# Turning the adjacency mask inside the first projection, and setting its diagonal inside the second: a two-layer graph-attention and expert network on one core

## The chip, the cores and the metric

One core of a Trainium2 chip runs the whole program in one launch. The metric is the device time in microseconds; the profile is of one execution, whose span runs from its first to its last instruction. PE is TensorE, DVE is VectorE, ACT is ScalarE, POOL is GpSimd, and SP is the engine that issues most DMAs. A trailing q (SPq) is an engine's own queue of instructions.

## The reference

```python
# N = 4096 nodes, 256 features, adj is 4096 x 4096 bool
x = x + elu(gat0(layernorm(x), adj))             # 4 heads of 64
x = x + moe0(layernorm(x))                       # 8 experts, top 2, hidden 1024
x = x + gat1(layernorm(x), adj | eye) + bias     # 8 heads of 32
x = x + moe1(layernorm(x)*gamma + beta)          # 8 experts, top 2, hidden 512
# gat: h = x @ W; e[i,j] = leaky_relu(e_src[i] + e_dst[j], 0.2), -inf where adj is 0
#      out = softmax(e) @ h
```

`e_src` and `e_dst` are each head's features times `a_src` and `a_dst`, two numbers for each node and head. A softmax of a leaky_relu of a sum needs only, for each pair of nodes, the sign of the sum; the kernel so compares instead of taking an exponential for every pair.

## The kernel before

The program is a row of blocks. A block is a program for each engine, with semaphores between them; at its end all engines meet, and nothing of the next block starts earlier. The blocks are: `constants`; `transpose_mask`; and then for each of the two layers `project`, (in the second layer `add_diagonal`,) the attention (`attention_split` in layer 0, `attention` in layer 1), `residual_gate` and `experts`.

**transpose_mask.** The attention wants the mask with the other node on the partitions. SP loads the 4096 x 4096 byte mask in 32 strips of 128 rows (512 KB each) into `rows`, four strips deep. PE takes pairs of bytes as f16 and turns a strip with 16 transposes into one of two PSUM buffers (`pt`); DVE shifts the bits left by 5 on the way to `blk` (L184), which holds two groups of four strips; ACT's queue stores a group (2 MB) to `mask_t` in DRAM (L196). Before DVE writes into a half of `blk` again, the store from it must have landed.

**project** (layer prefix `L0p`, `L1p`). 4096 tokens in 16 pairs of tiles (T = 16, a pair is 256 tokens), two pairs to an iteration of a hardware loop. For a pair: SP loads x (256 KB) into `XS`, which has room for two; DVE takes mean and variance (`BN_STATS`, `BN_AGGR`), ACT a square root, DVE the reciprocal and then the normalised rows `XN` (two TENSOR_SCALAR); PE turns `XN` (4 transposes), ACT copies the result to `XT`, PE multiplies by the weights (L338) and once more by the `e_src` columns (L340) so that the row vector of `e_src` comes out along the free axis; DVE copies h to `HB` and both scores to `SC`, ACT copies the row vector to `SR`. After the loop DVE takes the maximum of the whole of `HB` (L414), exponentials follow, and in 2H units (H heads, two scalings) DVE multiplies h by an exponential into `TM` (L438), ACT rounds it to f16 in `UV` (L376), and DVE stores what the rounding lost (L445).

**add_diagonal.** SP loads 16 pieces of `mask_t` (64 KB each), DVE ORs the diagonal in (L223), SP stores 16 pieces. The second layer's attention needs it; the first layer's mask must not depend on it.

**attention.** For each block of 1024 rows and each head, the row vector of `e_src` is loaded from DRAM (`s_rows`), broadcast to 128 partitions, into `SB`; ACT and DVE compare it with the other node's score, DVE ANDs it with the mask, PE multiplies.

**experts.** SP loads B1R, (gamma, beta,) and then for each of 8 experts W1 and W2, waiting for each pair before the next; a broadcast bias B2 of 1 MB goes out with expert 0's. DVE waits for B1R's transpose and for B2 before its first `place_part` (a copy of W1 into `WS`, L1241), and PE's first product waits for that.

## Time and profile before

| | us |
|---|---|
| median of 3 runs | 2934.71 (2927.9 to 2935.97) |
| the profiled execution, its own time | 2929.62 |
| its span | 2927.8 |
| TensorE's mean granted clock, share of full speed | 0.887 |

The profile's page cuts the span into 40 slices of 73 us and gives each engine's busy share in tenths: PE has 9 in most slices of the attentions and the expert stages, but 3, 4, 7 and 1 in the first four (mask and first projection) and 5, 6 and 0 in the three around the second projection. Busy shares over the span: PE 81%, DVE 67%, ACT 48%, POOL 14%. The block borders, read from the timeline: mask 16 to 116, first projection 116 to 286, first attention to 823, gate to 934, experts to 1485, second projection to 1662, diagonal to 1684, second attention to 2477, gate to 2579, experts to the end.

### The profile page before, as it was taken

Reading aid. Unit: us, or ns where it says so; the run is one execution under the profiler, and the core shown is the slowest. Engines: PE = TensorE matmul, PEld = TensorE weight load, DVE = VectorE, ACT = ScalarE, POOL = GpSimd, SP = SyncE. Lnnn points to the kernel's source line nnn. Section 1 sums busy time; section 2 is a strip of 40 time slices with the busy share of each in tenths; the row PEclk is TensorE's granted clock in tenths of the full one; section 3 lists DMA queues with packets and bytes.
Section 4 is the critical chain, followed back from the end, with each engine's and each line's share of the span. In section 5 each row is a group of like instructions: output and inputs, shape, how many; then the busy total and the mean of one; then the engine's idle time right before and its main releaser. Section 6 shows DMA issues by size and latency. Waiting matters only on the chain. (4 is left out here: it accounts for less than half of the span.)

```text
span 2927.8 us, 89179 instructions
## 1 busy us (share of the span) xinstructions
PE 2366.3 (81%) x35714; PEld 2220.5 (76%) x35714; DVE 1971.2 (67%) x3129; ACT 1418.5 (48%) x1646; POOL 409.4 (14%) x325
## 2 busy tenths in 40 slices
PE   3471999999953999999956089899899897668887
PEld 3340999999953999999944089899899897557776
DVE  2337889898965444444423789899899898544444
ACT  0123878787841222222212278788788785412232
POOL 1000000000031233333200000000000000036654
PEclk7675999999965999999977589999999998579999
DMA  7610120211043622222211030200201101353333
GB/s 271 220 40 23 67 75 18 76 35 64 11 152 101 212 38 38 38 38 39 30 40 30 29 103 25 83 25 25 82 25 54 54 18 55 122 167 63 60 62 44
DMA packets 131965, 201.29 MB, mean 69 GB/s; under 512 B 23036, under 2 KB 83676, under 8 KB 131292
## 3 DMA queue, kind: packets, MB, share of 16 engines
q1 hardware_dynamic: 87400, 140.42, 14.3%
q0 software_dynamic: 27648, 38.36, 7.8%
q10 hardware_dynamic: 16512, 16.78, 1.6%
q8 instruction: 295, 4.83, 0.7%
q14 instruction: 110, 0.90, 0.1%
HBM read 140.79 MB, written 54.73 MB: 67 GB/s over the span
## 5 line engine op out<-in xcount | busy, mean ns | idle before, releaser
L609 PE MATMUL L1a_po<-L_UV,L1a_M 128*128 128x132 f16 x8192 | 737.0, 223 | 124.4 <-DVE L1a_M L551 122.0
L609 PEld LDWEIGHTS L1a_po<-L_UV,L1a_M 128*128 128x128 fp8e4 x8192 | 725.3, 98 | 133.9 <-issue 131.5
L611 PE MATMUL L1a_po<-L_UV,L1a_MB 128*128 128x66 f16 x8192 | 734.8, 194 | 0.0
L611 PEld LDWEIGHTS L1a_po<-L_UV,L1a_MB 128*128 128x128 fp8e4 x8192 | 723.2, 98 | 0.0
L522 ACT ACTIVATE L1a_SS<-L1a_SB,L_BIGD 128x1024 fp8e4<-128x1024 f32 x512 | 572.9, 1151 | 121.6 <-DVE L1a_M L551 109.9
L773 PE MATMUL L0a_po<-L_UV,L0a_M 128*128 128x130 f16 x4096 | 508.9, 220 | 73.4 <-DVE L0a_M L708 73.4
L776 PE MATMUL L0a_po<-L_UV,L0a_M 128*128 128x65 f16 x8192 | 508.9, 196 | 0.2 <-issue 0.2
L776 PEld LDWEIGHTS L0a_po<-L_UV,L0a_M 128*128 128x128 fp8e4 x8192 | 508.6, 99 | 0.3 <-issue 0.3
L773 PEld LDWEIGHTS L0a_po<-L_UV,L0a_M 128*128 128x128 fp8e4 x4096 | 406.2, 99 | 74.2 <-issue 74.2
L674 ACT ACTIVATE L0a_SS<-L0a_SB,L_BIGD 128x1024 fp8e4<-128x1024 f32 x384 | 412.8, 1143 | 92.8 <-DVE L0a_M L708 92.7
L541 DVE TENSOR_SCALAR L1a_SS<-L1a_SB,L_NEGD 128x1024 uint8<-128x1024 f32 x512 | 384.4, 751 | 29.4 <-DMA L1a_SB<-L_s_rows 13.4
L551 DVE TENSOR_TENSOR L1a_M<-L1a_SS,L1a_MB 128x512 uint32<-128x512 uint32 x512 | 352.2, 689 | 8.6 <-DMA L1a_MB<-mask_t 5.8
L1217 ACT ACTIVATE L0e_GT<-L0e_HB 128x512 f32<-128x512 f32 x144 | 90.7, 630 | 416.8 <-DVE L0e_HB L1251 416.8
L1174 PEld LDWEIGHTS L0e_p<-L0e_XT,L0e_WS 128*128 128x128 f32 x2304 | 270.2, 193 | 13.6 <-DVE L0e_WS L1241 7.7
L1174 PE MATMUL L0e_p<-L0e_XT,L0e_WS 128*128 128x128 f32 x2304 | 270.8, 276 | 9.4 <-DVE L0e_WS L1241 9.4
L1185 PE MATMUL L0e_py<-L0e_W,L0e_GT 128*128 x1152 | 260.4, 379 | 0.0
L1185 PEld LDWEIGHTS L0e_py<-L0e_W,L0e_GT 128*128 128x128 f32 x1152 | 213.3, 190 | 26.1
L1130 POOL DMA_INDIRECT L1e_XS<-xn_rows,all_IDX x72 | 78.1, 1085 | 983.5 <-POOLq L69 961.9
L1251 DVE TENSOR_TENSOR L0e_HB<-L0e_p,L0e_B 128x512 f32<-128x512 f32 x144 | 99.6, 692 | 146.4 <-PE L0e_p L1174 145.6
L1174 PEld LDWEIGHTS L1e_p<-L1e_XT,L1e_WS 128*128 128x128 f32 x1152 | 136.5, 194 | 71.2 <-DVE L1e_WS L1241 68.6
L1174 PE MATMUL L1e_p<-L1e_XT,L1e_WS 128*128 128x128 f32 x1152 | 148.3, 283 | 44.7 <-issue 28.3
L706 DVE TENSOR_TENSOR L0a_M<-L0a_SS,L0a_MB 128x1024 uint32<-128x1024 uint32 x128 | 156.6, 1224 | 40.1 <-PE L0a_po L776 33.8
(314 smaller groups left out, 2701.6 us busy)
## 6 DMA issues: line engine op xcount, KB each, us to landing
mask_rows<-in_adj SPq DMA_DIRECT2D x32, 512.0 KB, 5.7
mask_t<-mask_blk ACTq DMA_DIRECT2D x8, 2048.0 KB, 16.3
L0a_MB<-mask_t SPq DMA_DIRECT2D x16, 1024.0 KB, 6.2
L0e_W<-in_L_ffn_W SPq DMA_DIRECT2D x16, 1024.0 KB, 7.2
L1a_SB<-L_s_rows SPq DMA_DIRECT2D x32, 512.0 KB, 3.7
L1a_MB<-mask_t SPq DMA_DIRECT2D x16, 1024.0 KB, 5.0
L0a_SB<-L_s_rows SPq DMA_DIRECT2D x16, 512.0 KB, 4.9
L1e_W<-in_L_ffn_W SPq DMA_DIRECT2D x16, 512.0 KB, 4.6
```

Source lines behind the costliest of these rows:

```text
L522: nc.scalar.activation(SS[:, u % NS, :].bitcast(F8).rearrange("p (i b) -> p b i", b=2)[:, 0, :], SB[:, h % NSB, :], ACT.Sigmoid, bias=BIGD ...
L541: nc.vector.tensor_scalar(SS[:, u % NS, :].rearrange("p (i b) -> p b i", b=2)[:, 1, :], SB[:, h % NSB, :], NEGD[:, 2 * t + 1, h:h + 1], fl ...
L551: nc.vector.tensor_tensor(M1[:, u % NM, :].bitcast(U32), SS[:, u % NS, :].bitcast(U32), MB[:, t, :].bitcast(U32), ALU.bitwise_and).then_in ...
L609: nc.tensor.matmul(o[:, 0:2 * W], m1[:, u % NM, q, bi, bj], uv, start=j == 0 and at == 0, stop=j == NT - 1, skip_group_check=True)
L611: last = nc.tensor.matmul(o[:, 2 * W:3 * W], mb[:, t, q, bi, bj], uv[:, W:2 * W], start=False, stop=j == NT - 1, skip_group_check=True)
L674: last = nc.scalar.activation(SS[:, q % NS, tt, :].bitcast(F8).rearrange("p (i b) -> p b i", b=2)[:, b, :], SB[:, h % NSB, :], ACT.Sigmoid ...
L706: nc.vector.tensor_tensor(M1[:, q % NM].bitcast(U32), SS[:, q % NS].bitcast(U32), mb, ALU.bitwise_and).then_inc(cut, 1)
L773: nc.tensor.matmul(sums[:, h % 2, a, bi, 0:2, :], m1[:, q % NM, tt, a, bi, bj], u, start=j == 0 and bi == 0, stop=j == NT - 1, skip_group_ ...
L776: last = nc.tensor.matmul(sums[:, h % 2, a, bi, 2, :], m0[:, q % NM, tt, a, bi, bj], v[:, part, :], start=False, stop=j == NT - 1 and part ...
L1174: last = nc.tensor.matmul(p1[:, (s * HV + v) % 2, q, :], WS[:, s % 2, c, h:h + P], XT[:, s % 2, c, :], start=c == 0, stop=c == KC - 1)
L1185: last = nc.tensor.matmul(py[:, s % 2, 0:DM], GT[:, s % 2, h, :], w, start=h == 0, stop=h == HT - 1)
L1251: nc.vector.tensor_tensor(HB[:, (s * HV + v) % 2], p1[:, (s * HV + v) % 2], bias, ALU.add).then_inc(biased, 1)
```

## The change

- `transpose_mask` and `add_diagonal` are gone as blocks. `project` takes them in: the first layer's with the mask, the second layer's with the diagonal.
- The loop of `project` is written out in 16 steps. x is loaded at once, in 8 DMAs of 512 KB, into `HB`, which is now the tensor `OUT` (the attention's output overwrites it later; rows of these views call it L_OUT). The statistics are read from it, ACT normalises it in place, and h is written over it.
- In each step PE turns pair i, multiplies pair i-1 and, in layer 0, turns ("flips") one strip of the mask in two halves of 8 transposes; DVE shifts the first half, ACT multiplies the second by 32 while copying it. The other 16 strips are done two to a unit of the 8 units after the loop.
- `e_src` no longer has a product of its own: the columns in `SC` are copied to `S2`, turned by PE, copied to `SR` by ACT and stored as 16 x H rows of 256; the attention gathers four such rows to a partition.
- The maximum of h is taken pair by pair into `MT`, and a short one after the loop.
- In layer 1 SP loads the diagonal's 16 pieces behind x and the bias, DVE ORs at step 4, SP stores them.
- In `experts`, expert 0's W1 and W2 go out first, then B1R (gamma, beta); B2 goes out with expert 1's; DVE waits for B2 only in its first `out_part`, and for B1R's transpose behind its first `place_part`.

```diff
 def project:
         @block.sync
-            with sp.Fori(0, T // 2) as i:
-                for k in range(2):
-                    wait_apart(sp, tally, normed, i * 2 + (k + 1))
-                    sp.dma_start(XS[:, k], xv[:, bass.ds(i * 2 + k, 1)]).then_inc(x_loaded[k], 16)
+            for g in range(8):
+                sp.dma_start(HB[:, 4 * g:4 * g + 4, :]..., xv[:, 2 * g:2 * g + 2]).then_inc(x_loaded[g], 16)
+                if g == 1:
+...
             if bias is not None:
                 sp.dma_start(BI[:], ...).then_inc(bias_loaded, 16)
+            if diagonal is not None:
+                for t in range(T):
+                    sp.dma_start(DG[:, t, :], mask_d[:, t, t * DW:(t + 1) * DW]).then_inc(d_loaded, 16)
+                sp.wait_ge(ored, 1)
+                for t in range(T):
+                    sp.dma_start(mask_d[:, t, t * DW:(t + 1) * DW], DG[:, t, :]).then_inc(d_stored, 16)
+            for s in range(strips):
+                if s >= A:
+                    sp.wait_ge(flipped, 2 * (s - A + 1))
+                sp.dma_start(rows[:, s % A, :], adj_v[s]).then_inc(rows_loaded[s % A], 16)
+            sp.wait_ge(s_out, 2)
+            sp.dma_start(s_rows, SR[:]...).then_inc(s_stored, 16)
         @block.tensor
+            def flip(step):
+                for m in halves(step):
+                    s = m // 2
+                    pe.wait_ge(rows_loaded[s % A], 16 * (s // A + 1))
+                    if m >= 2:
+                        pe.wait_ge(moved_act if m % 2 else moved_dve, m // 2)
...
+            for i in range(T):
+                turn(i)
+                if i:
+                    multiply(i - 1)
+                flip(i)
+            multiply(T - 1)
+            pe.wait_ge(s_ready, 1)
...
+            for n in range(NU):
+                flip(T + n)
         @block.scalar
+            def store(g):
+                act.wait_ge(moved_dve, A * (g + 1))
+                act.wait_ge(moved_act, A * (g + 1))
+                act.dma_start(mask_t[...], blk[:, g % 2]).then_inc(m_stored[g % 2], 16)
+            def move(step):
+                for m in halves(step):
+                    if m % 2:
+...
+                        act.wait_ge(flipped, m + 1)
+                        if g >= 2:
+                            act.wait_ge(m_stored[g % 2], 16 * (g // 2))
+                        nc.scalar.activation(blk[...], pm[:, 1].bitcast(U16), ACT.Copy, scale=float(1 << MASK_SHIFT)).then_inc(moved_act, 1)
+                        if a == 1 and g:
+                            store(g - 1)
+            for i in range(T):
+                if i + 2 < T:
+                    root(i + 2)
+                if i + 1 < T:
+                    norm(i + 1)
+                copy(i)
+                move(i)
         @block.vector
+            stat(0)
+            stat(1)
+            scale(0)
             if bias is not None:
                 dve.wait_ge(bias_loaded, 16)
+            for i in range(T):
+                if i + 2 < T:
+                    stat(i + 2)
+                if i + 1 < T:
+                    scale(i + 1)
+                if i:
+                    take(i - 1)
+                move(i)
+                if i == 4 and diagonal is not None:
+                    dve.wait_ge(d_loaded, 16 * T)
+                    nc.vector.tensor_tensor(DG..., DG..., eye..., ALU.bitwise_or).then_inc(ored, 1)
...
+            for n in range(1, NU):
+                rise(n)
+                move(T + n - 1)
                 low(n - 1)
 def attention:
-                    sp.dma_start(SB[:, h % NSB, :], s_rows[h:h + 1, bass.ds(ib * IB, IB)].broadcast_to([P, IB]))
+                    sp.dma_start(SB[:, h % NSB, :]..., sv[h:h + 1, bass.ds(ib * (IB // (2 * P)), IB // (2 * P)), :].broadcast_to(...))
 def experts:
         @block.vector
-            dve.wait_ge(b1_turned, 1)
-            nc.vector.tensor_copy(B1[:]..., py[:, 0, 0:E * HT]).then_inc(b1_copied, 1)
-            dve.wait_ge(b1_copied, 1)
-            dve.wait_ge(b2_loaded, 16)
...
             place_part(0)
+            dve.wait_ge(b1_turned, 1)
+            nc.vector.tensor_copy(B1[:]..., py[:, 0, 0:E * HT]).then_inc(b1_copied, 1)
```

On PE, in the first projection before, one iteration of the loop did two pairs, each product in two parts (ISA rows are waits; pt holds transposes, ph the product, pr the row vector).

```order
L330 MATMUL L0p_pt<-all_ident,L0p_XN 128x128 x4
L325 ISA
L327 ISA
L330 MATMUL L0p_pt<-all_ident,L0p_XN 128x128 x4
L333 ISA
L334 ISA
L335 ISA
L338 MATMUL L0p_ph<-L0p_WC,L0p_XT 128x264 x4
L340 MATMUL L0p_pr<-L0p_XT,L0p_WC 4x256 x2
```

The same place now: a step is a turn, the product of the pair before, and 16 transposes of the mask (pm, from `rows`).

```order
L264 MATMUL L0p_pt<-all_ident,L_OUT 128x128 x4
L273 MATMUL L0p_ph<-L0p_WC,L0p_XT 128x264 x4
L255 MATMUL L0p_pm<-all_ident,L0p_rows 128x128 x16
L264 MATMUL L0p_pt<-all_ident,L_OUT 128x128 x4
L273 MATMUL L0p_ph<-L0p_WC,L0p_XT 128x264 x4
L255 MATMUL L0p_pm<-all_ident,L0p_rows 128x128 x16
```

The turn of a pair moved ahead of the product of the one before it, the row-vector product is gone, and the mask's transposes stand behind each product.

On DVE, in the first projection now, a step is this (MT is the maximum by pairs, blk the mask's strip; before, this engine also had two TENSOR_SCALAR for a pair, L399 and L400, and no row of the mask).

```order
L385 BN_STATS L0p_ST<-L_OUT 128x6 x2
L390 BN_AGGR L0p_MV<-L0p_ST 128x2 x2
L397 RECIPROCAL L0p_RS<-L0p_SDEV 128x2
L398 SCALAR_TENSOR_TENSOR L0p_NB<-L0p_MV,L0p_RS 128x2
L404 COPY L_OUT<-L0p_ph 128x512
L407 COPY L0p_SC<-L0p_ph 128x16
L408 TENSOR_REDUCE L0p_MT<-L_OUT 128x1
L418 TENSOR_SCALAR L0p_blk<-L0p_pm 128x8x64
```

The normalising left DVE; a maximum and half a strip came to it.

On ACT, in the first projection now, two steps around a store of the mask (SDEV is the square root, L_OUT the normalising).

```order
L306 ACTIVATE L0p_SDEV<-L0p_MV,L0p_EPT 128x2
L311 ACTIVATE L_OUT<-L_OUT,L0p_NB,L0p_RS 128x256 x2
L319 COPY L0p_XT<-L0p_pt 128x512
L335 ACTIVATE L0p_blk<-L0p_pm 128x8x128
L325 DMA mask_t<-L0p_blk 2048x1x1024
L306 ACTIVATE L0p_SDEV<-L0p_MV,L0p_EPT 128x2
L311 ACTIVATE L_OUT<-L_OUT,L0p_NB,L0p_RS 128x256 x2
```

ACT took over the normalising and half of each strip, and stores a group behind the second strip of the next one.

## Rows read from the trace of the kernel before

**Rows 1.** Windows: us, busy (count) of each engine, granted clock, DMA share, GB/s.

```profile
16.00:116.00 100.00, 46.71 (x512) 42.85 (x512) 38.54 (x32) 0.00 (x0) 0.00 (x0) 0.72 0.96 336
...
131.00:236.00 105.00, 73.69 (x256) 45.91 (x256) 38.51 (x134) 29.14 (x54) 0.00 (x0) 0.77 0.12 35
...
298.00:823.00 525.00, 509.23 (x12288) 508.69 (x12288) 458.82 (x493) 411.08 (x382) 0.00 (x0) 0.98 0.13 44
```

**Rows 2.** Waits in the mask's stage: who for whom, us, times, longest.

```profile
DVE mask_blk L184 <- DMA mask_t<-mask_blk: 33.3, 3, 11.1
```

**Rows 3.** Groups of the mask's stage: the shift on DVE.

```profile
L184 DVE TENSOR_SCALAR mask_blk<-mask_pt 128x1024 uint32<-128x1024 uint32 x32 | 38.5, 1223 | 67.8 <-PE mask_pt L172 34.4 <-DMA mask_t<-mask_blk 33.3
```

**Rows 4.** Timeline of the mask's stage: start us, us; one strip's transposes.

```profile
33.98 1.06 PE L172 MATMUL mask_pt<-all_ident,mask_rows 128*128 128x128 f16 x16 [1.36 <-DVE mask_blk L184]
...
35.88 1.88 PE L172 MATMUL mask_pt<-all_ident,mask_rows 128*128 128x128 f16 x16 [0.84 <-DMA mask_rows<-in_adj]
```

**Rows 5.** The line of the mask's stores, L196 (2 MB each, 8 of them).

```profile
DMA to landing us min/median/max: 9.0/16.3/17.4
```

**Rows 6.** DMA issues: the row vectors of the first attention.

```profile
L0a_SB<-L_s_rows SPq DMA_DIRECT2D x16, 512.0 KB, 4.9
```

**Rows 7.** Groups of the first projection, by form.

```profile
L405 DVE COPY L0p_HB<-L0p_ph 128x512 f32 x16 | 11.1, 692 | 61.8 <-PE L0p_pr L340 61.8
...
L363 ACT COPY L0p_XT<-L0p_pt 128x512 f32<-128x512 f32 x16 | 9.4, 587 | 20.9 <-PE L0p_pt L330 20.9
...
L391 DVE BATCH_NORM_STATS2 L0p_ST<-L0p_XS 128x6 f32<-128x256 f32 x16 | 6.6, 415 | 8.6 <-DMA L0p_XS<-in_x 8.6
L399 DVE TENSOR_SCALAR L0p_XN<-L0p_XS,L0p_MV,L0p_RS 128x256 f32<-128x256 f32 x16 | 6.6, 414 | 2.2
```

**Rows 8.** Timeline: a turn and a product on PE in the first projection.

```profile
144.20 0.66 PE L330 MATMUL L0p_pt<-all_ident,L0p_XN 128*128 128x128 f32 x4 [4.27 <-DVE L0p_XN L400]
...
231.90 2.05 PE L338 MATMUL L0p_ph<-L0p_WC,L0p_XT 128*128 128x264 f32 x8
```

**Rows 9.** Timeline: normalising on ACT in the first gate.

```profile
846.77 2.08 ACT L937 ACTIVATE L0g_XR<-L0g_Y,L0g_NB,L0g_RS 128x256 f32<-128x256 f32 x4
```

**Rows 10.** Timeline: borders inside the first projection and behind it.

```profile
131.10 2.26 PE L330 MATMUL L0p_pt<-all_ident,L0p_XN 128*128 128x128 f32 x8 [3.15 <-DVE L0p_XN L400]
...
236.18 8.68 DVE L414 TENSOR_REDUCE L0p_MX<-L0p_HB 128x1 f32<-128x8192 f32 x1
...
247.91 2.29 DVE L438 TENSOR_TENSOR L0p_TM<-L0p_HB,L0p_EX 128x2048 f32<-128x2048 f32 x1
...
280.36 4.68 DVE L445 TENSOR_TENSOR L_UV<-L0p_TM,L_UV 128x2080 f16<-128x2080 f32 x2
...
286.49 0.36 SPq L655 DMA_DIRECT2D L0a_SB<-L_s_rows  x1
```

**Rows 11.** Timeline: borders of the second projection and of the diagonal.

```profile
1490.49 3.67 SPq L288 DMA_DIRECT2D L1p_AB<-in_L_gnn_a_dst  x8
...
1502.50 2.18 PE L330 MATMUL L1p_pt<-all_ident,L1p_XN 128*128 128x128 f32 x8 [3.17 <-DVE L1p_XN L400]
...
1608.81 8.68 DVE L414 TENSOR_REDUCE L1p_MX<-L1p_HB 128x1 f32<-128x8192 f32 x1
...
1663.03 7.47 SPq L213 DMA_DIRECT2D diag_d<-mask_t  x16
...
1684.24 1.75 SPq L494 DMA_DIRECT2D L1a_SB<-L_s_rows  x3
```

**Rows 12.** Timeline: both expert stages, expert 1's load and the first copy.

```profile
944.46 0.37 SPq L1118 DMA_DIRECT2D L0e_W<-in_L_ffn_W  x1
...
949.12 1.23 DVE L1241 COPY L0e_WS<-L0e_W 128x2048 f32 x1 [11.77 <-issue]
...
2587.65 0.37 SPq L1118 DMA_DIRECT2D L1e_W<-in_L_ffn_W  x1
...
2592.04 0.69 DVE L1241 COPY L1e_WS<-L1e_W 128x1024 f32 x1 [10.52 <-DMA L1e_B<-in_L_ffn_b]
```

More of the change, by code:

```diff
@@ L228, in project @@
-def project(nc, tally, tag, H, D, xv, w_rows, w_cols, a_src, a_dst, bias, ident, s_rows, UV, NEGD, BIGD, AL, BE):
+def project(nc, tag, H, D, xv, w_rows, w_cols, a_src, a_dst, bias, ident, s_rows, UV, NEGD, BIGD, AL, BE, HB, mask=None, diagonal=None):
     D1 = D + 1
     C = DM + 2 * H
+    NU = 2 * H
+    A = 4
+    HALF = T // 2
+    strips = NT if mask is not None else 0
     with ExitStack() as ctx:
@@ L272, in project, with halves @@
         n_w = KC + 2 * H
+        def halves(step):
+            a, b = (step, step + 1) if step < T else (T + (step - T) * (strips - T) // NU, T + (step - T + 1) * (strips - T) // NU)
+            return range(2 * a, 2 * b) if strips else ()
         @block.sync
@@ L347, in _, with root, norm @@
-            act.sem_inc(row_out, 2)
+            def root(i):
+                act.wait_ge(stats, i + 1)
+                nc.scalar.activation(SD[:, i % 2, :], MV[:, i % 2, :, 1], ACT.Sqrt, bias=EPT[:, 0:1]).then_inc(std, 1)
+            def norm(i):
+                act.wait_ge(scaled, i + 1)
+                for b in range(2):
+                    last = nc.scalar.activation(HB[:, 2 * i + b, :], HB[:, 2 * i + b, :], ACT.Identity, bias=NB[:, i % 2, b:b + 1],
+                                                scale=RS[:, i % 2, b:b + 1])
+                last.then_inc(normed, 1)
@@ L372, in _ @@
             nc.scalar.activation(BE[:], Z[:, 3], ACT.Exp).then_inc(exps, 1)
-            for n in range(2 * H):
+            for n in range(NU):
                 h, g = divmod(n, 2)
-                act.wait_ge(scaled, n + 1)
+                act.wait_ge(risen, n + 1)
                 nc.scalar.copy(UV[:, h, :, 2 * g, :], TM[:, n % 2]).then_inc(hi_done, 1)
+                move(T + n)
+            if strips:
+                store(strips // A - 1)
+                for k in range(2):
+                    act.wait_ge(m_stored[k], 16 * (strips // A // 2))
@@ new lines, in move @@
+            def move(step):
+                for m in halves(step):
+                    if m % 2 == 0:
+                        s = m // 2
+                        g, a = divmod(s, A)
+                        dve.wait_ge(flipped, m + 1)
+                        if g >= 2:
+                            dve.wait_ge(m_stored[g % 2], 16 * (g // 2))
+                        nc.vector.tensor_scalar(blk[:, g % 2, 0:HALF, 2 * P * a:2 * P * (a + 1)].bitcast(U32), pm[:, 0].bitcast(U32),
+                                                MASK_SHIFT, None, ALU.logical_shift_left).then_inc(moved_dve, 1)
@@ L443, in low @@
                 dve.wait_ge(hi_done, n + 1)
[L444 removed]
+                dve.wait_ge(risen, n + 1)
                 ch.link(nc.vector.tensor_tensor(UV[:, h, :, 2 * g + 1, :], TM[:, n % 2], UV[:, h, :, 2 * g, :], ALU.subtract))
[L447 to L449 removed]
+            rise(0)
+            for n in range(1, NU):
+                rise(n)
+                move(T + n - 1)
                 low(n - 1)
[L451 removed]
+            move(T + NU - 1)
+            low(NU - 1)
 def attention(nc, tally, tag, H, D, IB, s_rows, mask_t, UV, NEGD, BIGD, AL, BE, OUT):
@@ L1111, in _ @@
         def _(sp):
-            sp.dma_start(B1R[:], b1.rearrange("e (h p) -> (e h) p", p=P)).then_inc(b1_loaded, 16)
-            if affine:
-                for m, v in enumerate((gamma, beta)):
-                    for c in range(KC):
-                        sp.dma_start(GB[:, m, c, :], v[c * P:(c + 1) * P].rearrange("(p o) -> p o", o=1)).then_inc(gb_loaded, 16)
             for e in range(E):
@@ L1120, in _ @@
                 if e == 0:
+                    sp.dma_start(B1R[:], b1.rearrange("e (h p) -> (e h) p", p=P)).then_inc(b1_loaded, 16)
+                    if affine:
+                        for m, v in enumerate((gamma, beta)):
+                            for c in range(KC):
+                                sp.dma_start(GB[:, m, c, :], v[c * P:(c + 1) * P].rearrange("(p o) -> p o", o=1)).then_inc(gb_loaded, 16)
+                if e == 1:
                     sp.dma_start(B2[:].rearrange("p e d -> p (e d)"),
```

316 lines of the change are left out of this document (132 added, 184 removed).

## The prediction

> **What bounds the kernel now.** I read the granted clock first, then the page's 40 slices for the stretches in which PE is not near 9 tenths, then windows at the blocks' borders, and inside the slow stretches the groups, the waits and the timeline. In the attention PE is busy 509 of 525 us at clock 0.98 [rows 1]; nothing of this change can speed that up. The two stretches to look at are those before it. The mask's 100 us have every engine half idle, but the DMA engines at 0.96 and 336 GB/s [rows 1]: the stage is bound by moving 33.6 MB (16.8 in, 16.8 out), and DVE's 33.3 us of waiting for stores [rows 2] are what that looks like from an engine. The projection's 105 us of loop have the opposite picture: DMA at 0.12, PE 74 us busy, DVE 39, ACT 29 [rows 1], so no engine is full and the time is latency, one after another inside an iteration. Then DVE alone works from 236.2 to 285.0 (280.36 + 4.68) [rows 10]. The two stages want different resources and a block border keeps them apart. The second projection has the same form and ends in 21.2 us, 1663.0 to 1684.2 [rows 11], for the diagonal.
>
> **The change, part by part.** All sums go against the profiled execution's own 2929.6 us (span 2927.8), which lies 5 us under the median.
>
> *Layer 0, head.* The mask's stage starts at 16 and PE's first turn in the projection came 15 us after its block's start (116 to 131.1 [rows 1, 10]). Now the projection starts at 16, so its first turn comes at 31. But SP issues six of the eight x loads only behind the small AB loads, some 8 us in, and the mask's first strip behind them: 3.1 + 0.5 MB at 336 GB/s [rows 1] are 10.8 us, with 2 us of latency (an estimate) strip 0 is there at 37. PE is in order, so its wait for strip 0 holds the second turn too: 6 us lost, counted in.
>
> *Layer 0, the 16 steps.* PE: turn 0.66, product 2.05 [rows 8], 16 transposes of the mask 1.06 [rows 4], 3.8 us; with 0.5 for three handovers 4.3. DVE: two statistics 0.83, copy of h 0.69 [rows 7], a sixteenth of the 8.68 us maximum 0.54 [rows 10], half a strip 0.61 [rows 3], and some 0.9 for the small ones, 3.6. ACT: normalising 1.04 (2.08 for four [rows 9]), copy of XT 0.59 [rows 7], half a strip, 1024 elements, under twice the 512-element copy, 1.17 [rows 7], square root 0.3: 3.1. PE is slowest. With some steps at the low clock I take 4.5. That is 15 x 4.5 = 67.5 behind the first flip (37 + 1.9 = 39): 106.5, and 3 for the last product and copy, 109.5. The table load that stood in each iteration goes too; it lay beside other work.
>
> The normalising is the place where a rule speaks against the change. Two tiles of it took DVE 0.83 us (2 x 0.414 [rows 7]), and take ACT 1.04 [rows 9], so it got dearer by 0.21. The Trainium skill (ScalarE: Activation LUTs, Rules for kernel authors) says of adds and multiplications: use VectorE, not ScalarE. The trace agrees on the price of one; by the rule the kernel would lose 32 x 0.21 = 6.7 us over both layers if ACT set the step. By the sums above DVE would stand at 4.4 with it and be the slowest, and ACT has 1.2 us of room, so I count the move as no loss; if ACT did set the step, the sum would be 6.7 worse.
>
> *Layer 0, to the first unit.* Before: 236.18 to 247.91, 11.7 us, 8.68 of them the maximum [rows 10]. The maximum goes, two short operations come (0.5): 3.5, so 113. `e_src`'s transposes and copies lie beside it; the product L340 that made it is gone from the loop.
>
> *Layer 0, the eight units.* Before: 247.91 to 285.04, 4.64 each [rows 10]. Each now has two strips: on DVE two halves, 1.2 us. pm has one buffer for each engine, so PE can't turn DVE's half of the second strip before DVE has moved that of the first: 8 transposes and handovers between them, 0.9. 6.8 x 8 = 54. Behind a strip that opens a group is a wait for the store of two groups earlier. That store is issued behind the second strip of the group before; in the units that leaves one unit and one rise, 6.8 + 2.4 = 9.2 us. The stores took 9.0 to 17.4 us [rows 5], the median 16.3 with the DMA engines full. Here the units want 4.2 MB in 13.6 us, 309 GB/s, so less than full but not by much. I take 12, so three waits of 3 us: 54 + 9, to 176. DVE's rise and low stand behind that wait, which is why it costs.
>
> *Layer 0, end.* The last store is issued at the end and must land: 9.0 [rows 5] (the one at the end ran alone), 0.6 of issue, and 1.45 to the next block as now (285.04 to 286.49 [rows 10]): **187 against 286.5, 99.5 us less.** All of the DMA is 37.8 MB, 112 us at 336 GB/s from about 20: it would be done at 132 and does not bound the whole.
>
> *Layer 1.* No mask; PE 2.7 + 0.5 = 3.2, DVE 3.6 - 0.6 = 3.0 a step; I take 3.4. The bias is now issued behind all of x, and DVE waits for it ahead of its first step. AB's loads ended at 1494.2 (1490.49 + 3.67 [rows 11]), now 0.3 later; 3.1 MB behind them at 336 GB/s are 9.4, with latency the bias is there at 1506, and the second turn at 1508.5, where the first was at 1502.5. 15 x 3.4 = 51, 2.4 for the OR (2048 words, twice the shift's 1.22 [rows 3]), 3 for the last pair: 1565 against 1608.8, 44 less. The maximum: 8.2 less. The diagonal's 32 DMAs lie behind x's loads in SP's queue and beside the steps, nobody waits for them but the OR, and its stores end long before the block: 20 of the 21.2 us gap go, 1 stays for the border. **72 less.** If the cover were gone, the 20 would be back.
>
> *Experts.* SP issued expert 1's weights, behind its wait for expert 0's, at 944.46 and 2587.65; DVE's first copy began at 949.12 and 2592.04, 4.7 and 4.4 later, both for the 1 MB B2 [rows 12]. That goes. Small DMAs ahead of the weights (1 and 5, at 0.46 each by AB's 3.67 for 8 [rows 11]) give 0.5 and 2.3; 1 back for B1R, gamma and beta, which now land behind the weights. **11 less.** B2 lands behind expert 1's weights, well before the first `out_part`.
>
> *Attention.* Row vectors come as four runs of 1 KB instead of one of 4 KB per partition. A load landed in 4.9 us [rows 6] and has a head's time, 525/16 = 32.8 us [rows 1], so it hides: 0. At the stage's start it doesn't; 0 to 2 us each, within the range.
>
> Sum: 2929.6 - 99.5 - 72 - 11 = 2747. The median lies above that execution; I say **2750**.
>
> **Rivals.**
> 1. *Overlap is better than that*: steps at 3.9 and 3.1, no waits for stores: 9 + 5 + 9 = 23 less, 2727. For it: the engines' sums; against it: every handover in the trace leaves a gap. 0.13.
> 2. *The stores set the pace*: they land in 16.3 as in the mask's stage. In the steps the room is 3 x 4.5 = 13.5, two waits of 2.8; in the units three of 7.1 instead of 3: 18 more, 2768. For it: DMA near full; against it: the reads stop when their four buffers are full, and then the store has the engines alone. 0.15.
> 3. *PE stays at the low clock*: 1.88 for the mask's 16 transposes against 1.06 [rows 4], with everything twice as long a step is 7.8 and 5.9: 50 + 37 more, 2837; half of the steps so, 2794. For it: 0.72 and 0.77 granted in these stages now, with PE idle for about 4 us (4.27 [rows 8]) in every iteration before the turn. Against it: the new loop has no such gap, and a slow PE is a full PE. 0.12.
> 4. *The change does not overlap*: PE, in order, waits for a strip in each step and the projection waits with it. Then only the shorter loop, the maximum, layer 1 and the experts count: 52 + 72 + 11 less, 2795. Against it: four strips are loaded ahead and one needs 3.1 us of DMA (1.05 MB), less than a step. 0.05.
> 5. *Slower*: the gathers of row vectors outlast the head they are hidden behind. A first-layer load would have to take over 32.8 us, and each us above it costs 16; to eat 182 us it must land in 44, nine times the 4.9 it takes now [rows 6, 1]. I know of no row that suggests it. 0.02.
>
> The forecast itself, 2735 to 2765, has 0.5; 0.03 is for faster ends of another size.
>
> **Numbers.** About 0.3% (9 us) is what a measurement of this kernel can tell from no change. Only case 5 is slower; all others are far outside that. Range 2712 to 2800: it holds the forecast, rivals 1, 2 and 4 and rival 3 up to half of its steps. Faster 0.97, same 0.01, slower 0.02.
>
> **What would show it.** The first `L0a_SB` issue near 187, the first `L1a_SB` load 172 us before its old place. PE's turns 4.5 us apart in layer 0, 3.4 in layer 1. The granted clock above 0.9 in the steps. The mask's stores landing in about 12. DVE waiting about 3 us for them, three times, in the units. In layer 1 DVE waiting for `L1p_BI` until about 1506 on the old scale. The first W copy of each expert stage directly behind expert 0's weights. The forecast is wrong if PE's turns are over 6 us apart, if the waits for stores add up to over 20 us, or if the attention's 525 us change by more than 3.

## The result and the profile after

The changed kernel takes 2784.67 us (2775.76 to 2795.12, 4 runs) against 2933.86 (2927.9 to 2935.97): ratio 0.9497, interval 0.9474 to 0.952. That is 149 us less, where I had said 184. It lies inside the range of 2712 to 2800, but outside the 2735 to 2765 of the forecast itself, and two terms were wrong, in opposite directions. The profiled execution took 2775.76 us, with a span of 2773.5. By the blocks' borders the 154.3 us between the two spans divide like this (each stage from the first DMA that SP issues in it to the first of the next):

| stage | before | after | difference | predicted |
|---|---|---|---|---|
| layer 0: mask and projection, to the first `L0a_SB` | 286.5 | 165.5 | -121.0 | -99.5 |
| layer 0: attention | 537.2 | 542.2 | +5.0 | 0 |
| layer 0: gate, experts | 661.3 | 655.8 | -5.5 | -5.5 |
| layer 1: projection and diagonal | 199.1 | 126.3 | -72.8 | -72 |
| layer 1: attention | 792.8 | 838.6 | +45.8 | 0 |
| layer 1: gate, experts | 450.8 | 445.1 | -5.7 | -5.5 |

The attention, whose program the change touches only where it loads the row vectors, gave back a quarter of what the rest gained.

Windows of the changed kernel, which answer to [rows 1]: layer 0's steps, its units, its attention, and last layer 1's attention, the same window of the kernel before under it.

```profile
37.50:93.00 55.50, 51.89 (x431) 44.45 (x430) 45.30 (x141) 40.50 (x72) 0.00 (x0) 1.00 0.75 249
99.00:156.00 57.00, 28.29 (x240) 23.14 (x240) 46.64 (x41) 30.81 (x24) 0.00 (x0) 0.62 0.71 247
165.52:700.00 534.48, 507.01 (x12242) 505.86 (x12243) 458.58 (x489) 418.07 (x388) 0.00 (x0) 0.97 0.17 50
1489.75:2328.40 838.65, 737.96 (x16384) 733.48 (x16384) 745.34 (x1248) 621.65 (x548) 0.00 (x0) 0.95 0.19 43
```

```profile
1684.24:2477.00 792.76, 738.70 (x16384) 729.54 (x16384) 744.00 (x1248) 620.22 (x548) 0.00 (x0) 0.97 0.14 46
```

In the steps PE is busy for 93% at clock 1.00, which is 2.4 GHz, the higher of its two levels, and the DMA engines, at a share of 0.12 here before [rows 1], carry the mask at 0.75 beside it. In layer 1's attention all engines do the same work in the same busy time; the 46 us are idle time. The DMA share rose from 0.14 to 0.19 for as many bytes.

One step of layer 0 in the timeline of the changed kernel (start, us, engine, line, operation):

```profile
60.01 0.68 DVE L418 TENSOR_SCALAR L0p_blk<-L0p_pm 128x512 uint32<-128x512 uint32 x1
60.19 1.02 ACT L335 ACTIVATE L0p_blk<-L0p_pm 128x1024 uint16<-128x1024 uint16 x1
60.36 2.02 PE L273 MATMUL L0p_ph<-L0p_WC,L0p_XT 128*128 128x264 f32 x8
60.61 0.74 DVE L385 BATCH_NORM_STATS2 L0p_ST<-L_OUT 128x6 f32<-128x256 f32 x2
...
61.91 1.09 ACT L311 ACTIVATE L_OUT<-L_OUT,L0p_NB,L0p_RS 128x256 f32<-128x256 f32 x2
...
62.22 1.06 PE L255 MATMUL L0p_pm<-all_ident,L0p_rows 128*128 128x128 f16 x16
62.42 0.69 DVE L404 COPY L_OUT<-L0p_ph 128x512 f32<-128x512 f32 x1 [0.55 <-PE L0p_ph L273]
62.91 0.56 ACT L319 COPY L0p_XT<-L0p_pt 128x512 f32<-128x512 f32 x1
...
63.11 0.60 PE L264 MATMUL L0p_pt<-all_ident,L_OUT 128*128 128x128 f32 x4
...
63.24 0.68 DVE L408 TENSOR_REDUCE L0p_MT<-L_OUT 128x1 f32<-128x512 f32 x1
```

The next half strip on DVE stands at 63.83, 3.8 us behind the first; over all steps the mean is 3.49, from the group of the partial maximum:

```profile
L408 DVE TENSOR_REDUCE L0p_MT<-L_OUT x16: 674/674/677, 42.2 to 94.6; 128x1 f32<-128x512 f32 x16
```

The mask's stores and the row vectors of the first attention in the changed kernel, which answer to [rows 5] and [rows 6]. The first of these lines is that of the stores, the second that of the loads of `L0a_SB`, the third that of `L1a_SB` (all: us from issue to landing):

```profile
DMA to landing us min/median/max: 7.9/11.1/13.0
...
DMA to landing us min/median/max: 4.8/5.9/13.0
...
DMA to landing us min/median/max: 7.9/8.5/18.9
```

In the kernel before the last of them read

```profile
DMA to landing us min/median/max: 3.5/3.7/12.4
```

It is the line of layer 1, which I had not put beside layer 0's: there the loads went from 4.9 to 5.9 us and here from 3.7 to 8.5. And this is what stood idle in the stage, from the waits of the changed kernel (who, for whom, us, times, longest):

```profile
PEld L1a_po L643 <- issue: 29.7, 20, 4.0
DVE L1a_SS L573 <- issue: 18.4, 3, 6.2
PE L1a_po L641 <- issue: 15.0, 11, 2.5
...
PE L1a_po L643 <- issue: 12.3, 9, 3.8
```

Of these the kernel before has only DVE's, 9.6 us in three times, at the ends of a block of rows (the weight loads, PEld, stand still with PE, so their row is not added). PE's 20 stalls of 27.3 us in sum (15.0 + 12.3), in which it waited for nothing that the profile shows, are new. Two of them in the timeline, with the load of `L1a_SB` that was under way before each:

```profile
1630.09 0.37 SPq L525 DMA_DIRECT2D L1a_SB<-L_s_rows  x1
...
1640.05 0.22 PE L641 MATMUL L1a_po<-L_UV,L1a_M 128*128 128x132 f16 x1 [2.23 <-issue]
1655.41 0.37 SPq L525 DMA_DIRECT2D L1a_SB<-L_s_rows  x1
...
1665.12 0.21 PE L643 MATMUL L1a_po<-L_UV,L1a_MB 128*128 128x66 f16 x1 [1.51 <-issue]
```

The second load landed 7.9 us behind its issue, at 1663.3, and PE went on at 1665.1. The rest of the 46 us: 12.7 at the stage's start, where the three first loads stand ahead of the mask's on the queue (first matmul 11.6 us behind the first issue before, 24.3 after), and 8.8 at the block ends (18.4 - 9.6). 27.3 + 12.7 + 8.8 = 48.8, which covers the 45.8. At the start it is data that comes late; DVE waits for the mask, 13.6 us here and 5.8 before:

```profile
1513.15 0.69 DVE L583 TENSOR_TENSOR L1a_M<-L1a_SS,L1a_MB 128x512 uint32<-128x512 uint32 x1 [13.61 <-DMA L1a_MB<-mask_t]
```

### The profile page after: what moved, and what is told of

Read it like the earlier page. It is cut to its first block and busy times, and to the rows that moved or that the text cites. A ratio compares the mean times of both kernels' runs of the same rounds, so it can differ in the third digit from the quotient of the medians.

```text
span 2773.5 us, 87958 instructions
## 1 busy us (share of the span) xinstructions
PE 2299.5 (83%) x35590; PEld 2192.7 (79%) x35590; DVE 1935.7 (70%) x3131; ACT 1449.1 (52%) x1699; POOL 411.8 (15%) x325
## 5 line engine op out<-in xcount | busy, mean ns | idle before, releaser
L643 PE MATMUL L1a_po<-L_UV,L1a_MB 128*128 128x66 f16 x8192 | 735.7, 194 | 12.3 <-issue 12.3
L573 DVE TENSOR_SCALAR L1a_SS<-L1a_SB,L_NEGD 128x1024 uint8<-128x1024 f32 x512 | 381.7, 746 | 34.8 <-issue 18.4
## 6 DMA issues: line engine op xcount, KB each, us to landing
mask_t<-L0p_blk ACTq DMA_DIRECT2D x8, 2048.0 KB, 11.1
```

The source lines that it names most:

```text
L573: nc.vector.tensor_scalar(SS[:, u % NS, :].rearrange("p (i b) -> p b i", b=2)[:, 1, :], SB[:, h % NSB, :], NEGD[:, 2 * t + 1, h:h + 1], fl ...
L643: last = nc.tensor.matmul(o[:, 2 * W:3 * W], mb[:, t, q, bi, bj], uv[:, W:2 * W], start=False, stop=j == NT - 1, skip_group_check=True)
```

## The experiments

Each is compared with runs of the kernel before on the same chip, 2927.9 to 2933.4 us in median. "Stage" is layer 1's attention, 792.8 us before and 838.6 after.

**Row vectors whole again.** Only the order of the rows in DRAM is changed back, by turning the scores in the order (head, pair).

```
-        S2 = sb("S2", [P, 2, T, H], F32)
+        S2 = sb("S2", [P, 2, H, T], F32)
...
-            sp.dma_start(s_rows, SR[:].rearrange("r m b -> r (m b)")).then_inc(s_stored, 16)
+            sp.dma_start(s_rows.rearrange("h (t m) -> (h t) m", m=2 * P), SR[:].rearrange("r m b -> r (m b)")).then_inc(s_stored, 16)
...
-                                 sv[h:h + 1, bass.ds(ib * (IB // (2 * P)), IB // (2 * P)), :].broadcast_to([P, IB // (2 * P), 2 * P])).then_inc(s_loaded[h % NSB], 16)
+                    sp.dma_start(SB[:, h % NSB, :], s_rows[h:h + 1, bass.ds(ib * IB, IB)].broadcast_to([P, IB])).then_inc(s_loaded[h % NSB], 16)
```

> The changed kernel with one thing undone: the row vectors lie in DRAM head by head again, so that each load of SB reads 4 KB in one piece per partition, as in the kernel before; all else stays. Theory 1, the four 1 KB pieces, 8 KB apart, cost layer 1's attention its 46 us: L1a_SB lands in 3.7 us again (8.5 in the changed kernel), the stage from L1a_SB's first issue to L1g_Y's takes 793 us (838.6), layer 0's attention 537 (542.2), and the whole 2735. Rival 2, the attention lost its time to something else that the change left behind (another place of the tiles in memory, the clock, the mask stored with its diagonal elsewhere in time): the loads land in 3.7 and the stage stays at 835 to 840, the whole at 2780.

2725.93 us (2725.09 to 2727.41), ratio 0.9309 (0.9293 to 0.9324): 59 us under the changed kernel. (The two were measured against different runs of the kernel before, which puts the difference at 55 us by the ratios.) Landing 3.8, stage 796.9, layer 0's attention 537.4 with landing 3.9. Theory 1 holds for 42 of the stage's 46 us; what the other 4 over 792.8 are stays open. The runs also lie closer together, within 0.1% where the changed kernel's spread over 0.7%.

**The distance or the size of the pieces.** Two kernels that keep four pieces of 1 KB. In the first a row takes 1.25 KB, so that a head's pieces lie 10 KB apart; in the second the rows are also in the order of heads, 1.25 KB apart.

```
-                    s_rows = nc.dram_tensor(f"{tag}_s_rows", [T * H, 2 * P], F32).ap()
+                    s_rows = nc.dram_tensor(f"{tag}_s_rows", [T * H, 2 * P + 64], F32).ap()[:, 0:2 * P]
```

> The changed kernel with its rows of s_rows 1.25 KB apart instead of 1 KB, so that the four pieces of a head lie 10 KB apart in layer 1 and 5 KB in layer 0, still 1 KB each. Theory 1a, the distance of 8 KB makes them slow: L1a_SB lands in 4 to 5 us, the stage takes 793 to 800, the whole about 2740. Theory 1b, it is the size of the pieces: landing stays at 8 to 9 us, the stage at 835 to 840, the whole at 2785. Layer 0, whose pieces lie 4 KB apart in the changed kernel and landed in 5.9, speaks for 1a so far.

> Head by head, but each piece of 1 KB in a row of 1.25 KB, so that the four pieces of a load are still four, and lie within 5 KB. Theory 1a (distance): landing near 4 us, stage 793 to 800, whole 2740. Theory 1b (size of pieces): 8 to 9 us, 835 to 840, 2785. If this one is fast and the one with 10 KB is slow, it is the distance but not the 8 KB as such.

10 KB apart: 2730.5 us (2725.49 to 2735.2), landing 4.1, stage 795.4. Near each other: 2729.44 us (2726.68 to 2731.08), landing 4.3, stage 796.9. Four pieces of 1 KB are nearly as good as one of 4 KB; it is the distance. Nor is it the number of packets: the kernel with whole loads moves 13,250 in the stage, and the changed kernel and both fast kernels with pieces 25,538 each.

**A smaller pad.** As the first of the two, with 8 elements instead of 64: pieces 8 KB and 256 bytes apart in layer 1.

> The changed kernel with its rows of s_rows 1056 bytes apart instead of 1024, so that a head's four pieces lie 8 KB and 256 bytes apart in layer 1. If any other distance than the power of two will do, L1a_SB lands in about 4.1 as with 10 KB, the stage takes 795 to 800 and the whole 2726 to 2732. If the pieces must differ in a higher part of the address, landing stays above 7 and the stage above 825, the whole above 2765.

2778.38 us (2761.87 to 2784.85), landing 8.4, stage 839.6: the second branch. 256 bytes more don't help, 2 KB more do.

**The gather alone in the kernel before.** The other direction: nothing of the change but the rows of 1 KB, stored and loaded as the changed kernel does.

```
-                    s_rows = nc.dram_tensor(f"{tag}_s_rows", [H, N], F32).ap()
+                    s_rows = nc.dram_tensor(f"{tag}_s_rows", [T * H, 2 * P], F32).ap()
```

> The kernel before with one part of the change: s_rows in rows of 1 KB, stored and read as the changed kernel does, nothing else. If the distance of 8 KB is by itself what costs the attention its time, layer 1's attention takes 792.8 + 42 to 46 = 835 to 840 us, layer 0's 537 + 5, and the whole 2928 + 50 = 2978 (2970 to 2985). Rival: the loss needs the changed kernel's surroundings (its tiles' places, its program's length), and this one stays within 10 us of 2928.

2972.6 us (2969.03 to 2975.43), ratio 1.0136 (1.0119 to 1.0153). The stage took 831.2, +38.4 (I had said +42 to +46), layer 0's attention 544.4, +7.2; landing 8.6. The layout is enough by itself, and it makes that kernel slower by 41 us.

**Late arrival, or transfers in flight.** The kernel with whole loads, plus loads into a tile that nobody reads, behind those of heads 3 to 7 of each block of rows.

```
                 for h in range(NSB - 1, H):
                     rows(h)
+                    wait_apart(sp, tally, idle_loaded, ii + (16 * (h - NSB + 2)))
+                    sp.dma_start(IDLE[:].rearrange("p (t m) -> p t m", m=2 * P),
+                                 xs[h:h + 1, bass.ds(ib * 4, 4), :].broadcast_to([P, 4, 2 * P])).then_inc(idle_loaded, 16)
```

> The kernel with whole 4 KB loads, and in layer 1's attention, behind the loads of heads 3 to 7 of each block of rows, a load that nobody waits for: four 1 KB pieces of x, 8 KB apart, broadcast to 128 partitions, 20 in all. The loads that count stay whole. Theory A, a slow load in flight holds up the instruction stream of PE (stalls that nothing shown releases, 1 to 4 us once a head): the stage grows by 15 to 25 us over that of the kernel with whole loads, with PE's and the weight load's idle time put down to issue coming back. Theory B, the loss is the late arrival of the row vectors themselves: the useless loads cost nothing and the stage stays within 2 us of 793.

2751.37 us (2749.55 to 2752.82), ratio 0.9392 (0.9376 to 0.9408), 25 us over the same kernel without them. Stage 822.7, +25.8, which is 1.3 us for each useless load; PE's stalls make 20.1 us in 11 times (8.6 + 11.5 below). The loads that count landed in 3.8. So theory A: nothing was late, and PE stood still all the same. Waits of this kernel in the stage:

```profile
DVE L1a_SS L579 <- issue: 21.6, 3, 8.1
PEld L1a_po L649 <- issue: 21.6, 11, 3.2
PE L1a_po L649 <- issue: 11.5, 7, 2.6
PE L1a_po L647 <- issue: 8.6, 4, 3.1
```

And the place of two stalls, each with the useless load before it:

```profile
1541.33 0.37 SPq L539 DMA_DIRECT2D L1a_IDLE<-in_x  x1
...
1551.27 0.21 PE L649 MATMUL L1a_po<-L_UV,L1a_MB 128*128 128x66 f16 x1 [0.92 <-issue]
...
1564.56 0.37 SPq L539 DMA_DIRECT2D L1a_IDLE<-in_x  x1
...
1575.49 0.27 PE L647 MATMUL L1a_po<-L_UV,L1a_M 128*128 128x132 f16 x1 [2.20 <-issue]
```

The two loads landed in 8.1 and 9.0 us, at 1549.4 and 1573.6; PE went on 1.9 us behind each. The control has the same loads in one piece of 4 KB:

> The control for the useless slow loads: the same 20 loads of 512 KB at the same places, but whole, 4 KB in one piece. If it is the slowness of a transfer that stalls PE's instruction stream, these cost next to nothing: landing 3.8, the stage 797 to 800 (796.8 without them, 822.7 with the slow ones), the whole 2726 to 2730. If it is the bytes or the number of transfers, the stage takes 815 to 823 here too, and the whole 2745 to 2752.

Stage 799.3, as theory A said, with `issue` waits of 0.8 us in two times on PE; the useless loads landed in 5.2 (I had said 3.8), where those in pieces took 9.0. The whole was 2735.92 (2733.49 to 2743.33), ratio 0.934, 10 over the kernel without useless loads and 6 over what I had expected; in its profile 4.0 of these stand ahead of the stage and 2.4 in it, so they say little of the loads. By the whole kernels the loads in pieces cost 15 us more than those in one piece; by the stage in the profiles it is 23. As many bytes and as many loads, and the stalls are all but gone. The kernels with pieces 10 and 1.25 KB apart do not stall either, so it is the slow transfer, not the pieces, that stalls PE.

**How far apart is slow.**

> A measurement: the useless loads of four 1 KB pieces with their pieces 2, 4, 12, 16 and 32 KB apart, behind the loads of heads 3, 4, 5, 6 and 7, four samples of each. 8 KB landed in 9.0 (the useless ones) and 8.5, 10 KB in 4.1, 1.25 KB in 4.3, 4 KB in 5.9. If powers of two are slow the more of the address they leave alike: 2 KB 4 to 5, 4 KB near 6, 12 KB near 6, 16 and 32 KB 9 or more. If it is the plain distance: 12, 16 and 32 KB like the 10 KB, near 4.

One run, read in its profile. Nobody waits for these loads, so I read them from the DMA engines' rate, in windows of 16 us that begin 2 us ahead of a useless load's issue: 40 slices of 0.4 us, in GB/s. The load of `L1a_SB` comes first, 0.7 us ahead, and the useless one makes the tail. Whole (from the control):

```profile
GB/s 0 41 0 0 0 61 225 215 399 338 113 215 277 297 266 184 72 0 0 0 0 0 0 0 0 0 0 0 41 0 0 0 0 0 20 0 0 0 0 0
```

8 KB apart (from the kernel with useless slow loads):

```profile
GB/s 41 0 0 0 0 72 164 358 399 210 164 110 74 92 79 26 5 90 77 90 38 59 84 79 84 33 87 125 62 0 0 0 0 0 0 0 61 0 0 0
```

And 4, 12 and 16 KB apart, from this one:

```profile
GB/s 0 0 0 0 0 72 266 225 369 215 218 228 174 156 105 164 166 156 128 21 41 0 0 0 0 0 0 0 0 20 0 0 0 41 0 0 0 0 0 0
...
GB/s 41 0 0 0 0 72 215 225 399 225 251 202 156 118 169 67 131 148 156 126 3 0 0 0 0 0 0 0 0 41 0 0 0 0 20 0 0 0 0 0
...
GB/s 0 0 0 0 0 61 184 307 369 225 192 131 82 67 0 64 90 90 82 67 41 87 92 82 87 77 84 26 97 0 0 0 0 0 0 0 0 0 41 0
```

By the middle slices of each tail it runs at about 270 GB/s whole, 80 at 8 KB, and 160, 150 and 80 at 4, 12 and 16; 32 KB looks like 16. So the plain distance is out (16 and 32 KB are slow), and of the other expectation the order held, 12 KB with 4 and 16 and 32 among the slow, but not the growth: they are no slower than 8 KB. What fits is the place of the four pieces within 8 KB. Multiples of 8 KB put all four at one place and get 80 GB/s; 4 and 12 KB put them at two and get 150 to 160; 10 KB and 1.25 KB put them at four and land in 4.1 and 4.3. Layer 0's attention goes along: 5 KB apart (four places, in the 10 KB kernel) its loads landed in 3.8, 4 KB apart in the changed kernel in 5.9. The small pad moves the last piece by only 768 bytes from the first one's place, and that is not enough. This rule was found from these distances and not tested on a new one. The 2 KB samples, which should be fast by it, lie beside the mask's loads and say nothing.

**Normalising on VectorE.** In the kernel with whole loads:

```
-                nc.vector.scalar_tensor_tensor(NB[:, i % 2, :], MV[:, i % 2, :, 0], -1.0, RS[:, i % 2, :], ALU.mult, ALU.mult).then_inc(scaled, 1)
+                for b in range(2):
+                    last = nc.vector.tensor_scalar(HB[:, 2 * i + b, :], HB[:, 2 * i + b, :], MV[:, i % 2, b, 0:1], RS[:, i % 2, b:b + 1],
+                                                   ALU.subtract, ALU.mult)
+                last.then_inc(normed, 1)
```

> The changed kernel with whole loads, and the normalising back on VectorE (subtract the mean, multiply, 0.83 us for the two rows of a step in the kernel before) instead of ScalarE. Theory, VectorE ends a step of layer 0's projection (3.5 us of work in a step of 3.5): the step becomes 3.5 - 0.16 + 0.83 = 4.2 us, 16 of them +10; in layer 1 VectorE's 2.8 becomes 3.5 against a step of 3.35, +2 to +3; in sum 2738 (2734 to 2745), against 2726 of the same kernel with ScalarE. Rival, the ScalarE rule holds here too: ScalarE's turn comes late and its chain sets the step, so that taking 1.04 us from it gains 5 us or more, 2720.

2733.34 us (2727.62 to 2734.7), ratio 0.9325 (0.9309 to 0.934), against 0.9309 (0.9293 to 0.9324) with it on ScalarE: the intervals overlap, so no difference is shown. By the profiles layer 0's projection took 4.7 us more and layer 1's 1.2 less; the steps are 3.59 us where they were 3.44, and 3.14 where they were 3.19. Neither the +10 nor the rival's -5. I had added VectorE's rows up to 3.5 us, but they overlap where one operation starts before the last is out: by the window of the changed kernel it is busy for 45.30 of 55.50 us, 2.85 in a step of 3.49, and has 0.64 free, about the 0.67 that the move adds. With the move it is busy for 50.35 of the same 55.50 us.

**The strips behind the projection.** Whole loads, all 32 strips in the eight units, none in the steps.

```
-            a, b = (step, step + 1) if step < T else (T + (step - T) * (strips - T) // NU, T + (step - T + 1) * (strips - T) // NU)
+            a, b = (0, 0) if step < T else ((step - T) * strips // NU, (step - T + 1) * strips // NU)
```

> The changed kernel with whole loads, and layer 0's 32 strips of the mask all behind the projection, four to each of the eight units, none in the steps. Theory, a strip costs a step little, since it lies beside the projection: the steps fall from 3.5 to about 3.1 us (VectorE loses 0.68 of its 3.5, and layer 1, which has no strips, steps at 3.35), 16 of them -6; a unit grows from 7.1 by two strips of 1.9 (the row from one half strip to the next, 118.69 to 120.62) to 10.9, eight of them +30; L0a_SB's first issue comes at 188 instead of 163.7, the whole at 2750 (2742 to 2758). Rival, beside the projection a strip costs as much as behind it: the steps fall to 2.4 us or less, and the whole stays within 5 us of 2726.

2780.9 us (2776.72 to 2784.05), ratio 0.9492 (0.9477 to 0.9507): 55 us more, twice what I expected. The steps fell as said, to 3.05 us, so a strip in a step costs 0.4. But a unit took 12.7 us and not 10.9 (89.0 for seven, in the first line below), and `L0a_SB` was first issued at 216.7, 53 us later. What was missing in my expectation stands in the window and the waits of the units:

```profile
L466 DVE TENSOR_TENSOR L0p_TM<-L_OUT,L0p_EX x8: 2282/2284/2290, 86.1 to 175.1; 128x2048 f32<-128x2048 f32 x8
```

```profile
90.00:210.00 120.00, 48.40 (x496) 40.77 (x496) 54.83 (x53) 45.91 (x40) 0.00 (x0) 0.70 0.72 245
```

```profile
L335 ACT ACTIVATE L0p_blk<-L0p_pm 128x1024 uint16<-128x1024 uint16 x32 | 32.7, 1023 | 70.4 <-DMA mask_t<-L0p_blk 39.6 <-PE L0p_pm L255 30.9
L418 DVE TENSOR_SCALAR L0p_blk<-L0p_pm 128x512 uint32<-128x512 uint32 x32 | 22.1, 691 | 62.1 <-DMA mask_t<-L0p_blk 34.4 <-PE L0p_pm L255 27.8
```

DVE stood 34.4 us waiting for stores, as in the old mask stage [rows 2]. Spread over steps and units, the same 33.6 MB need no such wait.

**The bias ahead of x's third group.** Whole loads and

```
+                    if bias is not None:
+                        sp.dma_start(BI[:], bias.rearrange("(a e) -> a e", a=1).broadcast_to([P, DM])).then_inc(bias_loaded, 16)
```

behind the AB loads, instead of behind all of x.

> The changed kernel with whole loads, and layer 1's bias loaded ahead of x's third group instead of behind all eight. VectorE then has nothing to wait 12.4 us for, and the second turn comes some 6 us sooner, layer 1's projection takes 119 to 120 us instead of 125.4, and the whole 2720 (2716 to 2724). Rival, x's first groups set the start anyway: nothing, 2726.

2720.44 us (2719.39 to 2720.57, 5 runs), ratio 0.9281 (0.9268 to 0.9294); layer 1's projection 118.3 us, 7.1 less. DVE's wait went from 12.4 us to

```profile
1372.78 0.75 DVE L385 BATCH_NORM_STATS2 L1p_ST<-L_OUT 128x6 f32<-128x256 f32 x2 [5.26 <-DMA L1p_BI<-in_L_gnn_bias]
```

This is the fastest kernel of the study: 64 us under the changed one, and 211 under the one before.

**The experts alone.** The kernel before with the changed one's `experts`.

> The kernel before with the experts of the changed one (bias and beta behind the first expert's weights, their turn behind the first tile's). If the gain of 5.5 and 5.4 us in the two stages is this edit's own, the whole is 2931 - 11 = 2920 (2917 to 2924). Rival, it came with the data's other placing in time: within 3 us of before.

2920.38 us (2918.81 to 2923.22), ratio 0.9964 (0.995 to 0.9977): 11 us, the edit's own.

## Why the prediction was right in sum and wrong in two terms

**The attention, "0: it hides".** This is the step that failed, by 51 us (5.0 and 45.8), and one of the signs that I had named for being wrong, an attention that changes by more than 3 us. I read the landing of one layer's loads, 4.9 us [rows 6], saw 32.8 us of cover, and carried that to the other layer, where the pieces lie 8 KB apart instead of 4 and each load lands in 8.5 us. That still hides as data: layer 1's head has 793/32 = 24.8 us for it. What I had not thought of is that a slow transfer in flight costs others. The useless loads show this without any waiter: 25.8 us for 20 of them. At the stage's start, where I had 0 to 2 us for loads that do not hide, it was 12.7. Rival 5 named this very transfer, but priced it as lateness (nothing below 32.8 us), and so gave it 0.02 as a case that undoes the whole; as a partial loss it was not a case of mine at all. Had it been, a transfer that shares its queues with other things and gets slower would have been worth a line with a price.

How a slow load holds up PE can be followed in the trace. The stage has a DMA queue of the kind "instruction" with packets of 16 KB (packets, MB, share of the DMA engines; q1 has the loads):

```profile
q1 hardware_dynamic: 25344, 33.56, 17.9%
q8 instruction: 138, 2.26, 1.1%
```

Half of these 138 packets start within 5.4 us of the one before. Take the second of the two stalls shown for the changed kernel, which ended at 1665.12. Its slow load was under way from 1655.4 to 1663.3. Packets by queue in the windows 1653.9 to 1662.6 (one line, no instruction packet), 1662.6 to 1664.0 and 1664.0 to 1671.0:

```profile
q1 hardware_dynamic: 499, 0.50, 39.4%
...
q1 hardware_dynamic: 29, 0.02, 5.6%
q8 instruction: 1, 0.02, 4.2%
...
q8 instruction: 2, 0.03, 2.0%
```

No block of instructions came until the load's last packets; one came with these, and two more followed quickly. Each of the 20 stalls is like this. It ends 1.2 to 1.6 us behind the landing of such a packet, and that packet had started 8.8 to 12.2 us behind the one before it. The 11 stalls beside useless slow loads show the same (1.3 to 1.5 us, 9.0 to 11.8). In the kernel before, with whole loads and with pieces 10 KB apart, two packets start over 8 us apart only three times, at the ends of a block of rows, and PE has no such stall. So PE waited for its own instructions, and these came late beside the slow load. This is read from the order of events in one profile of each kernel: no run varied the number of instructions, and why the packets fall behind a slow load is open.

The Trainium skill (Runtime: NRT & Kernel Launch, Instruction fetch mechanics) says that each sequencer fetches its program in blocks of 16 KB over a DMA queue of its own, and that crossing a block's end costs little, "mostly hidden". The trace agrees on the block, 2.26 MB in 138 packets, and on the cost where the other transfers are quick, where PE has no such stall. With slow transfers in flight it was not hidden: 27.3 us in the stage.

**Layer 0, -121.0 for -99.5.** The head was right: strip 0 was turned at 36.1 (37). The steps were mis-sized: 4.5 us predicted, 3.49 measured, 15 us in all. I had added 0.5 us of handovers to PE's 3.77 and rounded up for a low clock. The trace shows neither: the clock was 1.00, and while PE turns a strip, the waits of the turn and the product run out, so that PE is busy for 51.89 of 55.5 us. The measured step is even below the sum of the three single rows, since they overlap: the strip's transposes end at 63.28 and the next turn starts at 63.11. The rule of the Trainium skill that I had weighed (ScalarE: Activation LUTs, Rules for kernel authors) would have kept the normalising on VectorE; the trace has it at 1.09 us on ACT, and the experiment with it on VectorE was no faster (7 us slower by the medians, 5 by the ratios, within the intervals). Here the rule did not pay, since neither engine ends the step.

To the first unit: 99.2 for 113; the steps gave 15, and 2 went back between the last pair and the first unit (5.4 us for 3.5). The units are 7.1 us each, near the 6.8, but the three waits of 3 us for stores are gone: DVE waited 1.8 us in two times. The stores landed in 11.1 where I had 12, and the room was larger than I had it: from a store's issue at 106.5 to DVE's next half strip for the same buffer at 117.9 are 11.4 us, where I had 9.2. At the end the last store was issued at 156.0 and the next stage began 9.5 us later, for my 11.

```profile
118.72 2.90 PE L255 MATMUL L0p_pm<-all_ident,L0p_rows 128*128 128x128 f16 x24 [3.18 <-DVE L0p_blk L418]
119.77 0.69 DVE L418 TENSOR_SCALAR L0p_blk<-L0p_pm 128x512 uint32<-128x512 uint32 x1 [1.20 <-PE L0p_pm L255]
120.38 2.31 DVE L473 TENSOR_TENSOR L_UV<-L0p_TM,L_UV 128x2080 f16<-128x2080 f32 x1
```

The 1.20 in the middle row is the handover for DVE's second half strip, for which I had 0.9. So the first rival (steps at 3.9, no waits for stores) came true in this layer, and more than that.

**Layer 1, -72.8 for -72.** Each part held: DVE waited for the bias until 1385.30, which is 21.8 behind the block's start or 1506.9 on the old scale (1506); the steps took 3.25 us (3.4); the diagonal's stores were covered.

```profile
1385.30 0.75 DVE L385 BATCH_NORM_STATS2 L1p_ST<-L_OUT 128x6 f32<-128x256 f32 x2 [12.42 <-DMA L1p_BI<-in_L_gnn_bias]
```

**Experts, -11.2 for -11** (the gates with them; the experts alone 5.5 and 5.4). In layer 0 the first copy of W is held by its own weights alone. In layer 1 ScalarE waits a little longer for beta, the last of the small loads, as foreseen:

```profile
827.48 1.23 DVE L1270 COPY L0e_WS<-L0e_W 128x2048 f32 x1 [10.06 <-DMA L0e_W<-in_L_ffn_W]
...
2438.04 0.81 ACT L1241 ACTIVATE L1e_XT<-L1e_px,L1e_GB 128x128 f32<-128x128 f32 x2 [42.58 <-DMA L1e_GB<-in_L_ffn_beta]
```

**The clock.** Rival 3 did not come: the steps had 1.00. The units had 0.62, between 1.2 and 2.4 GHz, PE being busy there for half of the time (28.29 of 57.0), but PE's 1.5 us for a half strip and its handover hide behind DVE's copies.

**The sum.** 2929.6 - 121.0 - 72.8 - 11.2 would be 2724.6; the kernel with whole loads measures 2725.9. The 55 to 59 us between that and the changed kernel come with the layout of the row vectors.

That the changed kernel stayed inside the range is in part luck. The range reached up to 2800 for slow stores, a low clock or a change that does not overlap, and none of these came. What came was a loss of 51 us in the attentions, for which I had nothing but the 0 to 2 us at each start, and 21.5 us more gain in layer 0 than I had forecast hid part of it.

## What to carry to other kernels

Read a transfer's cost by what else is in flight, not only by whether its waiter has time: a load that nobody needs soon can still stall an engine that needs no data at all. When rows of DRAM are cut into pieces that are a multiple of 8 KB apart, put them in the order in which they are read, or pad them: 256 bytes for each row of 1 KB, which is 2 KB for each distance of 8, gave the time back; 256 bytes for each distance did nothing. And look at a changed access in each place where it is used, as the same line in two layers had distances of 4 and 8 KB.

## What the hardware showed that I had not expected

Four pieces of 1 KB, broadcast to 128 partitions, arrive at 150 to 160 GB/s at distances of 4 and 12 KB and at about 80 at 8, 16 and 32 KB; one piece of 4 KB arrives at about 270, and at 1.25 and 10 KB four pieces land nearly as soon (4.3 and 4.1 us for 3.8). The place within 8 KB fits all of this. The Trainium skill (DMA: Bandwidth & Descriptors, Latency and other measured facts) reports copies between HBM tensors that get slower with row pitches of large powers of two, 207 GB/s at 512 KiB and 103 at 4 MiB, and full rate again with 4 KiB of padding but not with 192 bytes. This trace agrees on the padding (2 KB more helped, 256 bytes did not) and shows the effect at 8 KB already, in loads that broadcast.

Beside a transfer of 0.5 MB that takes 8 to 9 us instead of 4, PE can lose up to 3.8 us in a stretch in which it has all of its data: 20 times beside the 32 loads of the stage, because a block of its instructions comes late. The changed kernel and the one with the small pad also scatter more from run to run, 0.7 and 0.8% against 0.1% with whole loads; but the kernel with useless slow loads scatters by 0.1% and the kernel before with the gather by 0.2%, so slow loads alone do not explain it.
